# The product with C taken between the second and the third scan chunk in the states of the tower

**Trace summary.** How to read it: one execution, slowest core, us unless ns; L and a number is a source line. 1 busy time by engine, 2 the same in 40 slices (tenths; PEclk the granted TensorE clock), 3 DMA queues, 4 the chain that set the end, 5 groups by cost and what they waited for, 6 DMA issues and landing times. The chain is left out here.

```text
span 1649.6 us, 16239 instructions
## 1 busy us (share of the span) xinstructions
PE 1254.3 (76%) x4360; PEld 599.0 (36%) x4387; DVE 1364.8 (83%) x1541; ACT 944.9 (57%) x1523; POOL 1219.4 (74%) x709
## 2 busy tenths in 40 slices
PE   3577787768788687786646689888987988898564
PEld 1232333324243332333225534353434434343323
DVE  2388888888898888889968689969997997899766
ACT  3566675765758566674624555564556555555474
POOL 5579788796987969789948369747883976697331
PEclk9699999898998989999986799999999989998877
DMA  4311010120102011020024100000000000000001
GB/s 66 108 52 51 1 77 26 54 68 0 78 33 78 26 52 52 0 78 26 0 93 164 33 1 0 1 1 0 0 0 0 0 0 0 1 0 0 9 1 38
DMA packets 26307, 52.40 MB, mean 32 GB/s; under 512 B 14392, under 2 KB 20288, under 8 KB 21376
## 3 DMA queue, kind: packets, MB, share of 16 engines
q1 hardware_dynamic: 25472, 50.12, 8.8%
q0 software_dynamic: 768, 1.57, 0.6%
HBM read 49.85 MB, written 1.84 MB: 31 GB/s over the span
## 5 line engine op out<-in xcount | busy, mean ns | idle before, releaser
L618 ACT ACTIVATE ps<-delta,A_tok 128x512 f32<-128x512 f32 x384 | 257.4, 685 | 139.0 <-DVE decay L929 87.9
L414 POOL TENSOR_TENSOR dbu<-xdt,arena 128x1536 f32<-128x1536 f32 x86 | 303.7, 3532 | 0.1
L482 POOL TENSOR_TENSOR dbu<-xdt,delta 128x512 f32<-128x512 f32 x192 | 243.8, 1284 | 41.7 <-ACT delta L779 38.5
L1354 PE MATMUL ps<-arena,ident 128*128 128x512 f32 x512 | 266.6, 646 | 10.0 <-DVE arena L934 10.0
L771 ACT ACTIVATE ps<-delta,A_mix 128x512 f32<-128x512 f32 x192 | 131.9, 687 | 196.9 <-DVE hs L1137 175.9
L1137 DVE TENSOR_TENSOR_SCAN hs<-ps,dbu 128x512 f32<-128x512 f32 x192 | 220.9, 1206 | 16.2 <-issue 16.2
L1477 PE MATMUL ps<-xdt,arena 128*128 128x512 f16 (+1 forms) x412 | 162.2, 394 | 55.1 <-DVE h L1126 25.2
L489 POOL TENSOR_TENSOR zs<-zs,decay 128x1024 f32<-128x1024 f32 x64 | 150.7, 2354 | 24.7 <-DVE decay L1142 14.9
L929 DVE TENSOR_TENSOR_SCAN hs<-ps,dbu 128x512 f32<-128x512 f32 x129 | 148.6, 1203 | 19.1 <-ACT ps L618 12.0
L1478 PE MATMUL ps<-xdt,arena 128*128 128x512 f16 (+1 forms) x412 | 161.6, 392 | 0.0
L1479 PE MATMUL ps<-xdt,arena 128*128 128x512 f16 (+1 forms) x412 | 161.4, 392 | 0.0
(11 more groups left out here) (239 smaller groups left out, 2422.0 us busy)
## 6 DMA issues: line engine op xcount, KB each, us to landing
arena<-b_scratch SPq DMA_DIRECT2D x32, 1024.0 KB, 4.7
xdt<-in_L_attn_W_in SPq DMA_DIRECT2D x3, 1536.0 KB, 7.0
decay<-in_L_attn_W_in SPq DMA_DIRECT2D x3, 1536.0 KB, 6.4
out<-h SPq DMA_DIRECT2D x4, 384.0 KB, 2.6
arena<-in_L_tok_in_proj_w SPq DMA_DIRECT2D x2, 576.0 KB, 6.1
zs<-in_L_ffn_w_in SPq DMA_DIRECT2D x1, 768.0 KB, 9.3
arena<-in_L_tok_out_proj_w SPq DMA_DIRECT2D x2, 288.0 KB, 4.2
decay<-in_L_attn_W_in SPq DMA_DIRECT2D x1, 576.0 KB, 4.2
```

Source lines behind the costliest of these rows:

```text
L414: g.tensor_tensor(dbu_slot(i), xdt_t, row.to_broadcast([P, NC, T]), ALU.mult).then_inc(s("dbu_done"), 1)
L482: g.tensor_tensor(dbu[:, n % 2, c, :], xdt_m[:, c, :], b_m[:, c, :], ALU.mult).then_inc(s("m_dbu_done"), 1)
L618: A(bank(decay_bank(n, c)), delta2[:, it % 2, c, :], ACT.Exp, scale=A_tok[:, it // SEQS, c, n:n + 1]).then_inc(s("decay_ready"), 1)
L1354: last = mm(bank(c), ident[:, :], prod[:, n % 2, c, :], start=False, stop=n == NS - 1)
```

**Starting point.**

| quantity | value |
|---|---|
| median of 3 runs | 1652.44 us (1652.36 to 1653.33) |
| the profiled execution | 1651.36 us, span 1649.6 us |
| DVE busy | 1364.8 us (83%) |
| PE busy | 1254.3 us (76%) |
| POOL busy | 1219.4 us (74%) |
| ACT busy | 944.9 us (57%) |
| granted TensorE clock, mean | 0.898 of full speed |

**Computes.**

```python
def _selective_scan(u, delta, A, Bm, Cm, D):
    deltaA = jnp.exp(delta[..., None] * A)
    dBu = delta[..., None] * Bm[:, :, None, :] * u[..., None]
    ...
    _, h = jax.lax.associative_scan(comb, (deltaA, dBu), axis=1)   # h = deltaA*h + dBu
    y = jnp.einsum('bldn,bln->bld', h, Cm)
    return y + u * D
...
h = _L0_tok_ref(x, ...)                        # 2 layers; the tower
h = h + _L0_attn_ref(_layernorm(h, axis=-1), ...)
h = h + _L0_ffn_ref(_layernorm(h, axis=-1), ...)
```

**Modification.** In `unit` of the DVE program the product with C for chunks 0 and 1 is issued between the scans of chunks 1 and 2; before, it was issued behind the scan of chunk 2. All waits and counts stay as they were. The product waits with `scan_done` for the two scans that it reads; this is now a wait for the instruction directly ahead of it on the same engine.

```diff
--- before.py
+++ after.py
@@ -918,20 +918,25 @@
                 dve.wait_ge(s("sp_summed"), nx + 1)
                 v.tensor_tensor(delta2[:, nx % 2], sp_e[:, :, :], sp_r, ALU.add).then_inc(s("delta_ready"), 1)
 
+            def scan_chunk(it, n, c):
+                i = NS * it + n
+                dve.wait_ge(s("decay_ready"), NC * i + c + 1)
+                if c == 0:
+                    dve.wait_ge(s("dbu_done"), i + 1)
+                if c == NC - 1 and i >= 2:
+                    dve.wait_ge(s("tail_ready"), i - 1)
+                v.tensor_tensor_scan(hs_slot(n)[:, c, :], bank(decay_bank(n, c)), dbu_slot(i)[:, c, :], 0.0, ALU.mult, ALU.add).then_inc(scan_done, 1)
+
             def unit(it, n):
                 i = NS * it + n
-                for c in range(NC):
-                    dve.wait_ge(s("decay_ready"), NC * i + c + 1)
-                    if c == 0:
-                        dve.wait_ge(s("dbu_done"), i + 1)
-                    if c == NC - 1 and i >= 2:
-                        dve.wait_ge(s("tail_ready"), i - 1)
-                    v.tensor_tensor_scan(hs_slot(n)[:, c, :], bank(decay_bank(n, c)), dbu_slot(i)[:, c, :], 0.0, ALU.mult, ALU.add).then_inc(scan_done, 1)
+                for c in range(NC - 1):
+                    scan_chunk(it, n, c)
                 dve.wait_ge(s("c_copied"), i + 1)
                 if i >= 2:
                     dve.wait_ge(s("head_summed"), i - 1)
                 dve.wait_ge(scan_done, NC * i + NC - 1)
                 v.tensor_tensor(prod[:, n % 2, 0:NC - 1, :], hs_slot(n)[:, 0:NC - 1, :], ps[:, C_BANK:C_BANK + 1, :].to_broadcast([P, NC - 1, T]), ALU.mult).then_inc(s("c_used"), 1)
+                scan_chunk(it, n, NC - 1)
 
             def gate(it):
```

**Predicted.** DVE was taken to set the pace in the tower's plain states; 1.4 us a pass remaining and about -0.7 through state 5 gave +0.6 to +0.7, 5 us in eight passes: 1657 us, 8 times in 10 within 1645 to 1667.

**Effect.** Run time went up by 0.67%.

The changed kernel takes 1662.62 us (median of 6 runs, 1661.28 to 1670.45) against 1652.56 us for the kernel before, run beside it (1652.15 to 1654.33). The ratio is 1.0067, 95% interval 1.0048 to 1.0086: slower by about 10 us. Medians and ratios in this document leave out an execution over 1.5% longer than the fastest of its kernel; there was one, of 4000.52 us, in an experiment. The profiled execution took 1662.6 us, its span is 1660.8 us (1649.6 before). The last instruction of the tower on DVE, the last addition to `h`, starts at 861.3 us against 850.5: 10.8 of the 11.2 us of span are lost in the tower.

What follows compares the result with a forecast made beforehand.

Steps and rivals of the forecast that it cites:

- The wait as the price: DVE, plain states: 0.08 us overlap lost plus 0.08 us gap, priced at 0.15 us in each of 128 states, 19 us.
- What the waits swallow: DVE waits at states 6 and 12 absorb the loss of states 6 to 12, about 1.0 us a pass; 1.4 remain.
- The chain through state 5: State 5's product, releasing PE's projection, needs only ACT's copy of C, no decay or scan ahead: about -0.7 us a pass.
- The sum of 0.6 to 0.7 us a pass: Whole pass: remaining 1.4 us loss and about -0.7 us through state 5, giving 5 us in eight passes.

**Why the kernel got slower, and what the prediction had right and wrong.**

The main cause: the product now reads what the instruction directly ahead of it on DVE has just written, and waits for that scan's end. In a plain state the product starts 0.13 us behind the scan where it had started 0.08 us ahead of the end of the third scan, and it is itself 0.03 us longer; a state takes 4.71 us in place of 4.48. That is about 0.23 us a state, or 29 us over 128 states, most of which DVE's other waits swallow. With the product put back behind the third scan, but made to wait for it, a state took 4.72 us. With the new order but nothing to wait for, the product reading a fixed buffer, it took 4.47 us. So the wait is shown from both sides as the cause of the longer state.

The wait accounts for about half of the 10 us. The other half has a second cause that came with the change: TensorE's clock fell to its lower level (the half clock) in output projections that had run at the full clock in the trace before. With extra matmuls that kept TensorE busy ahead of them, the changed kernel took 1658.91 us, 4.8 us above the kernel before beside it (ratio 1.0032, 1.0019 to 1.0044), in place of 10 us. That what is left then is the wait's is argued, not measured alone: the new order without the wait made an undisturbed pass 0.6 us shorter (0.2 without what the clock saved there), so no loss is left for the order.

The changed kernel was forecast at 1657 us within 1645 to 1667, and took 1662.62 us. The direction and the range hold; that the size isn't further off is in part luck, as terms of the forecast were wrong in opposite directions. Point by point:

- **The wait as the price: right in kind, too small in size.** The prediction took 0.15 us a state, 19 us in all, from the taps behind a drain (0.08 us of gap and 0.08 us of lost overlap). The gap behind the scan is 0.13 us, and the product longer. This is the term that was mis-sized: 0.23 in place of 0.15 us. The Trainium skill, page "VectorE: DVE Perf Modes", section "The DRAIN you can't avoid", has eight copies on DVE take the same time with a semaphore behind each as with one behind the last, and concludes that the semaphore costs nothing extra there. In this case the measurement says otherwise for an instruction that waits on the one ahead: with a wait that is over earlier, the instructions overlap by 0.08 us, and with the wait on the instruction ahead they stand 0.13 us apart.

- **What the waits swallow: the wrong part.** The prediction had the loss of states 6 to 12 vanish in DVE's waits at states 6 and 12, and that of the nine other states remain, 1.4 us a pass. It came out nearly the other way. The stretch of states 7 to 12 got longer by 0.82 us in a pass, and the wait at state 12 shrank only from 3.48 to 3.20 us. That wait is for POOL's softplus step, and POOL on its way there waits for DVE: its products for chunk 2 follow the third scan, which now ends later in the state. POOL's timeline, before and then after:

```profile
418.42 1.27 POOL L422 TENSOR_TENSOR arena<-decay,b_sb 128x512 f32<-128x512 f32 x1
...
423.05 1.27 POOL L422 TENSOR_TENSOR arena<-hs,b_sb 128x512 f32<-128x512 f32 x1
...
437.43 2.63 POOL L422 TENSOR_TENSOR arena<-decay,b_sb 128x512 f32<-128x512 f32 x1 [0.43 <-PE ps L1360]
```

```profile
422.17 1.27 POOL L422 TENSOR_TENSOR arena<-decay,b_sb 128x512 f32<-128x512 f32 x1 [0.28 <-DVE decay L928]
...
426.88 1.27 POOL L422 TENSOR_TENSOR arena<-hs,b_sb 128x512 f32<-128x512 f32 x1
...
436.91 1.27 POOL L422 TENSOR_TENSOR arena<-hs,b_sb 128x512 f32<-128x512 f32 x1 [0.63 <-DVE hs L928]
```

  POOL's products came 4.63 us apart before, a little more than a DVE state of 4.48; now they come 4.71 us apart, at DVE's pace. A wait for an engine that waits for you is no slack. The loss of the other states, in turn, was mostly swallowed: with the wait alone in the old order, in the one full pass that met no more of the half clock than the kernel before, the nine states cost about 2.1 us more on DVE, and PE's projection of B and C for the next pass, which DVE waits for behind state 6, started 0.72 us later, counted from the softplus sum at state 12.

- **The chain through state 5, about -0.7 us a pass: right for the order alone, and then right by luck.** With the new order and nothing to wait for, that projection started 0.62 us earlier in the undisturbed pass; in the changed kernel, where the wait takes most of this back, 0.13 us. Yet the rest of the pass, states 13 to 6, was 0.55 us shorter (63.30 against 63.85). Most of that is the clock: the projection took 4.71 us at a granted clock of 0.58, before 5.19 us at 0.52. With the new order in states 0 to 5 and 13 to 15 alone it started 0.11 us earlier, took 5.30 us at a clock of 0.51, and the stretch was as long as before (63.86). With the new order in states 6 to 12 alone, so without it at state 5, the projection took 4.09 us at 0.67 and the stretch was 0.8 us shorter.

- **The sum of 0.6 to 0.7 us a pass: close only by offsets.** An undisturbed late pass lost 0.27 us (99.25 against 98.98): 0.82 in states 7 to 12, 0.13 less up to the projection, and 0.48 less in the projection itself. Without that last term it would be 0.7 us, as forecast, but made up of other parts. The early passes lost 0.4 to 0.8. The last pass, which prepares no next one and has few waits to hide in, lost 2.8 us, one slow output projection among it, and still 1.8 us where TensorE was kept busy in both kernels; the prediction treated it as one of eight equal passes.

- **Not foreseen: TensorE's clock.** 2.8 us of the tower's 10.8 lie in the last two output projections (9.70 against 6.93 us from the gate to the last addition), and about 2.2 us in one pass (101.49 against some 99.3) whose first output projection took 3.90 in place of 2.22 us. In both the engine ran at the lower of its two levels, 1.2 GHz, for part of the time (granted clock 0.67 over the last stretch, against 1.00 before, and 0.56 over the 3.90 us). With small extra matmuls where TensorE stands idle ahead of these projections they took 2.22 us again, the tower lost 6.1 in place of 10.8 us, and the kernel took 1658.91 us, 3.4 us above a kernel before with the same matmuls (1655.48), which cost that kernel 1.3 us. So about half of the 10 us goes with the clock, up to two thirds by the second comparison. The Trainium skill, page "TensorE: Matmul & The Clock Gate", Part 1, has the clock follow how busy the engine has been lately; that the extra matmuls brought it back agrees.

The rival story, that the order as such costs (the third scan late, the product waiting for ACT's copy of C, 25.6 us of such waits), doesn't hold as it was put: these waits stand where other waits stood before, and in the one undisturbed pass the order gains. But the order without the wait also took 1660.77 us (ratio 1.0039, 1.0026 to 1.0052), because the first output projection met the half clock in most passes. Nor are the 20 us of the wait alone (1673.82 us, ratio 1.0115) the price of the wait: its undisturbed pass lost 0.8 us, the other full ones 2.8 to 3.5, and in those TensorE summed the products of more states at the half clock (four matmuls of such a sum took 3.37 in place of 1.98 us). Whether either of these two kernels would come nearer to the kernel before with TensorE kept busy wasn't tried.

Why the clock falls just there in one pass and not in the next stays open. It also differs from run to run (1661.28 to 1670.45 us for the changed kernel), and the kernel before isn't free of it: of 23 further executions one took 1660.61 us at a mean granted clock of 0.885, where two at 0.898 took 1651.91 and 1653.03. A few us of the times behind the tower go with it.

**What to carry to other kernels.**

Between an instruction and the one that reads its result on the same engine, keep one independent instruction: here the third scan did that job, and taking it away cost 0.23 us a state on DVE. When counting on a wait to swallow a delay, follow the awaited engine back first, and see whether it waits for you in turn. In a kernel with matmuls in short bursts, look at the granted clock of its short groups of matmuls before putting a difference of a few us down to the order of the work; here the clock made one step up to 1.1 us shorter and another up to 2.0 us longer.

**What was not expected of the hardware.**

A wait on the scan directly ahead left DVE 0.13 us idle, where a drain between taps left 0.08 us. The twelve matmuls of an output projection took 2.22 us at full clock and up to 4.21 us otherwise, and seven or eight small matmuls at a time in TensorE's idle stretches ahead of them kept them at full clock in all eight passes of the trace; in the kernel before, whose trace had no slow output projection, the same matmuls cost 0.12% (0.03 to 0.21%). The six matmuls of the projection of B and C took 5.30, 5.19, 4.71 and 4.09 us at granted clocks of 0.51, 0.52, 0.58 and 0.67, though the change touched DVE alone.
